# Angles and x requested from other queues, and tile 1's slot from its own comparison

## The edit

The angles are requested from ScalarE's queue, ahead of its other requests; SyncE's queue begins with x. Three one-element comparisons give tile 1's slot, need and base from the count of expert 0 before the table is computed; TensorE uses them for tile 1 and waits for the table only at tile 2. Tile 1 is turned behind the last rank, its low part is cut ahead of the table. Tile 4 is turned in the middle of tile 3's second layer rather than after tile 2's, with ScalarE's and VectorE's parts of it moved to the same step. SyncE reads the bases after its waits instead of before them.

```diff
 sync:
-            sp.dma_start(th[:, 0, :], theta.partition_broadcast(P)).then_inc(angles_in, 16)
-            sp.dma_start(th[:, 1, :], phi.partition_broadcast(P)).then_inc(angles_in, 16)
             load_pair(0)
             load_pair(1)
...
-            sp.wait_ge(table_ready, 1)
-            bases = [base_of(j) for j in range(1, 2 + len(EARLY))]
+            sp.wait_ge(second_known, 1)
+            second_base = sp.value_load(second_tile[0:1, SECOND_BASE:SECOND_BASE + 1], min_val=0, max_val=CAP - ET) + ET
...
-            for j in EARLY:
+            with sp.If(filled[1] < 1):
+                load_tile(1, second_base)
+            sp.wait_ge(table_ready, 1)
+            for j in range(2, 1 + len(EARLY)):
                 with sp.If(filled[j] < 1):
-                    load_tile(j, bases[j - 1])
-            load_tile(0, bases[-1])
+                    load_tile(j, base_of(j))
+            load_tile(0, base_of(1 + len(EARLY)))
 scalar:
+                (th[:, 0, :], theta.partition_broadcast(P), angles_in),
+                (th[:, 1, :], phi.partition_broadcast(P), angles_in),
                 (ids_i[:], itok.partition_broadcast(SUBJ), ids_in),
...
                 elif at(s, 4):
                     evict()
                     scale_out()
-                    round_rows()
                 elif at(s, 5):
+                    round_rows(4, 4)
                     scale_out()
                     round_rows()
 vector:
                 if at(s, 1):
-                    low_rows()
+                    load_meta(1, 1, 1, False)
                     split_hid()
...
                 elif at(s, 4):
                     split_hid()
                     sum_out()
-                    low_rows()
                 elif at(s, 5):
+                    low_rows(4, 4)
                     sum_out()
                     low_rows()
...
             dve.wait_ge(slots_ready, len(GROUPS))
+            nc.vector.tensor_scalar(second_tile[:, SECOND_SLOT:SECOND_SLOT + 1], carry[0:1, 0:1], float(ET), None,
+                                    ALU.is_le)
+            nc.vector.tensor_scalar(second_tile[:, SECOND_NEED:SECOND_NEED + 1], carry[0:1, 0:1], float(ET), 1.0,
+                                    ALU.is_le, ALU.add)
+            nc.vector.tensor_scalar(second_tile[:, SECOND_BASE:SECOND_BASE + 1], carry[0:1, 0:1], float(ET),
+                                    float(CAP - ET), ALU.is_le, ALU.mult).then_inc(second_known, 1)
             nc.vector.tensor_copy(pad_at[:], carry[0:1, :]).then_inc(pad_idx, 1)
             link(nc.vector.tensor_scalar(thresholds[:, 0:1], thresholds[:, 0:1], -1.0, None, ALU.add))
+            dve.wait_ge(hin_high, 2)
+            nc.vector.tensor_tensor(hin_lo[:, 1, :], hin_ps[1], hin_hi[:, 1, :], ALU.subtract).then_inc(hin_low, 1)
 tensor:
-                            def last_rank():
+                            def rank_and_next_rows():
                                 rank(len(GROUPS) - 1)
-
-                            def next_rows():
+                                turn_rows()
+
+                            def back_read():
                                 pe.wait_ge(rows_filled, PAIRS)
-                                turn_rows()
-
-                            first_layer(0, w_ready, 1, behind_first=last_rank, ahead_of_fifth=next_rows)
-                            pe.wait_ge(table_ready, 1)
+
+                            first_layer(0, w_ready, 1, behind_first=rank_and_next_rows, ahead_of_fifth=back_read)
                         else:
                             with if_real(pe, t, sure):
-                                slot = pe.value_load(table[0:1, T_SLOT, bass.ds(t, 1)], min_val=0, max_val=1)
-                                need = pe.value_load(table[0:1, T_NEED, bass.ds(t, 1)], min_val=1, max_val=E)
+                                if isinstance(t, int) and t == 1:
+                                    pe.wait_ge(second_known, 1)
+                                    slot = pe.value_load(second_tile[0:1, SECOND_SLOT:SECOND_SLOT + 1], min_val=0,
+                                                         max_val=1)
+                                    need = pe.value_load(second_tile[0:1, SECOND_NEED:SECOND_NEED + 1], min_val=1,
+                                                         max_val=2)
+                                else:
+                                    if isinstance(t, int) and t == 2:
+                                        pe.wait_ge(table_ready, 1)
...
                 elif at(s, 4):
                     first()
                     second()
-                    turn_rows()
                 elif at(s, 5):
-                    second()
+                    def fourth_rows():
+                        turn_rows(4, 4)
+
+                    second(between=fourth_rows)
                     turn_rows()
                     first()
```

More of the change, by code:

```diff
@@ L48 @@
 T_EXPERT, T_NEED, T_SLOT, T_BASE, T_SPLIT, T_LOAD, T_OTHER = range(7)
+SECOND_SLOT, SECOND_NEED, SECOND_BASE = range(3)
 LOOPED = MAXT - (MAXT - SURE + 1) % UNROLL
@@ L168, in moe_kernel @@
         full = sb("full", [1, 1 + len(EARLY)], I32)
+        second_tile = sb("second_tile", [1, 3], I32)
         total = sb("total", [1, 1], I32)
@@ L250, in moe_kernel @@
         full_known = sem("full_known")
+        second_known = sem("second_known")
         pad_idx = sem("pad_idx")
@@ L688, in step, with round_rows @@
             def step(s, u, sure):
-                def round_rows():
+                def round_rows(s=s, u=u):
                     if exists(s, 0):
@@ L1061, in step, with low_rows @@
             def step(s, u, sure):
-                def low_rows():
+                def low_rows(s=s, u=u):
                     if exists(s, 0):
@@ L1068, in low_rows @@
                                                     ALU.subtract).then_inc(hin_low, 1)
-                            if at(s, 1, 2, 3):
+                            if at(s, 2, 3):
                                 load_meta(s, i, u % UNROLL, False)
@@ L1262, in step, with turn_rows @@
             def step(s, u, sure):
-                def turn_rows():
+                def turn_rows(s=s, u=u):
                     if exists(s, 0):
@@ L1302, in first @@
                         if isinstance(t, int) and t == 0:
-                            def last_rank():
+                            def rank_and_next_rows():
                                 rank(len(GROUPS) - 1)
-                            def next_rows():
+                                turn_rows()
+                            def back_read():
                                 pe.wait_ge(rows_filled, PAIRS)
-                                turn_rows()
-                            first_layer(0, w_ready, 1, behind_first=last_rank, ahead_of_fifth=next_rows)
-                            pe.wait_ge(table_ready, 1)
+                            first_layer(0, w_ready, 1, behind_first=rank_and_next_rows, ahead_of_fifth=back_read)
                         else:
                             with if_real(pe, t, sure):
-                                slot = pe.value_load(table[0:1, T_SLOT, bass.ds(t, 1)], min_val=0, max_val=1)
-                                need = pe.value_load(table[0:1, T_NEED, bass.ds(t, 1)], min_val=1, max_val=E)
+                                if isinstance(t, int) and t == 1:
[7 more added lines that the diff above has]
+                                        pe.wait_ge(table_ready, 1)
+                                    slot = pe.value_load(table[0:1, T_SLOT, bass.ds(t, 1)], min_val=0, max_val=1)
+                                    need = pe.value_load(table[0:1, T_NEED, bass.ds(t, 1)], min_val=1, max_val=E)
                                 with pe.If(slot < 1):
@@ L1324, in second @@
                         t, i = s - 2, (u - 2) % 2
-                        slot = pe.value_load(table[0:1, T_SLOT, bass.ds(t, 1)], min_val=0, max_val=1)
+                        if isinstance(t, int) and t == 0:
+                            slot = 0
+                        else:
+                            slot = pe.value_load(table[0:1, T_SLOT, bass.ds(t, 1)], min_val=0, max_val=1)
                         pe.wait_ge(hid_low, (t + 1) * 2)
```

## The computation

```python
x = rotate(x, theta, phi)                  # groups of 4 features, by angles of the batch row
h = layernorm(x) * ln_g + ln_b             # per token
h = (h - mean_over_time) * rsqrt(var_over_time + 1e-8)
h = h * softplus(gamma(itok)) + beta(itok) # style from a small MLP
probs = softmax(h_flat @ router_w)         # 4096 tokens, 8 experts
gates, idx = top_k(probs, 2)               # normalised to sum 1
hid = relu(h_flat @ exp_w1[e] + exp_b1[e]) # 256 -> 1024
eout = hid @ exp_w2[e] + exp_b2[e]         # 1024 -> 256
out = x + sum over the two experts of gate * eout
```

## Where the time went without the edit

| | |
|---|---|
| time, median of 3 runs | 555.41 us (555.16 to 556.09) |
| the profiled execution: its time, its span | 554.16 us, 552.6 us |
| TensorE (PE) busy | 501.8 us, 91% |
| VectorE (DVE) busy | 344.6 us, 62% |
| granted TensorE clock, 110 to 124 us and 124 to 160 us | 0.88 and 1.00 |
| TensorE busy in 124 to 160 us, in 160 to 396 us | 35.70 us, 236.00 us |
| GpSimd's scatters (L502) | back to back at 1.28 us when not slowed, from before 82 us to 137.6 us |
| tile load `got`, 265 KB, request to landing | median 3.1 us |
| other requests to landing: itok (at 1.00 us), emb (1.44), hyp_b1 (2.49), all from ScalarE's queue | 2.7, 5.0, 6.8 us |

### Its profile

One profiled execution on the slowest core, in us unless ns is written; L12 is line 12 of the kernel. 1 busy time (PEld: TensorE's weight loads), 2 busy tenths in 40 slices (PEclk: granted clock), 3 DMA queues, 4 the chain that ended last, 5 costly groups with the idle time before them and its releaser, 6 DMA issues.

```text
span 552.6 us, 12345 instructions
## 1 busy us (share of the span) xinstructions
PE 501.8 (91%) x3417; PEld 466.5 (84%) x3418; DVE 344.6 (62%) x885; ACT 268.9 (49%) x573; POOL 297.6 (54%) x276
## 2 busy tenths in 40 slices
PE   0586868699999999999999999999999999999992
PEld 0485758699999999999999999999999999999991
DVE  4988899877544676465637654666456664655641
ACT  4698967323335444544453445434444445445330
POOL 3114778787542872776257543872377327742233
PEclk9999999989999999999999999999999999999996
DMA  4897553266863074217420733073314522142122
GB/s 117 248 379 225 185 196 108 104 183 190 216 118 48 23 207 65 39 51 188 68 38 20 209 48 48 22 212 53 52 25 161 107 39 42 31 61 31 20 27 35
DMA packets 42019, 58.55 MB, mean 106 GB/s; under 512 B 5520, under 2 KB 35600, under 8 KB 41840
## 3 DMA queue, kind: packets, MB, share of 16 engines
q0 software_dynamic: 18208, 35.27, 28.2%
q1 hardware_dynamic: 23440, 22.65, 14.1%
q10 hardware_dynamic: 320, 0.04, 0.0%
HBM read 32.40 MB, written 25.55 MB: 105 GB/s over the span
## 4 chain that ended last, share of the span: by engine, by line
PE 63%; DVE 15%; ACT 9%; issue 6%; POOL 3%; ACTq 1%; DVEq 1%; DMA 1%; POOLq 0%; SPq 0%
PE ps L1295 30%; PE ps L1333 20%; PE ps L1335 10%; POOL wts L550 3%; PE ps L1273 2%; DVE st L858 1%; ACT h_t L621 1%; DVE hid_hi L1083 1%; ACT z L608 1%; DVE st_t L865 1%; ACT hid L708 1%; ACT xr L598 1%; DVE y_raw L1096 1%; DVE y_raw L1099 1%; DMA th<-in_condB_phi_dram 1%
## 5 line engine op out<-in xcount | busy, mean ns | idle before, releaser
L1295 PE MATMUL ps<-hin_hi,wts 128*128 128x256 f32 x1184 | 221.4, 285 | 5.2 <-issue 4.9
L1333 PE MATMUL ps<-wts,hid_hi 128*128 x592 | 210.4, 395 | 0.0
L533 POOL DMA_INDIRECT out_dram<-y,dest x74 | 118.3, 1599 | 150.4 <-ACT y L721 134.7
L1295 PEld LDWEIGHTS ps<-hin_hi,wts 128*128 128x128 f32 x1184 | 186.2, 190 | 6.1 <-issue 5.3
L1295 PE MATMUL ps<-hin_lo,wts 128*128 128x256 f32 x592 | 167.0, 282 | 0.0
L1335 PE MATMUL ps<-wts,hid_lo 128*128 x592 | 165.9, 280 | 0.0
L708 ACT ACTIVATE hid<-ps,b 128x256 f32<-128x256 f32 x296 | 112.9, 489 | 65.9 <-DVE dest L1055 51.7
L1333 PEld LDWEIGHTS ps<-wts,hid_hi 128*128 128x128 f32 x592 | 111.1, 188 | 25.3
L721 ACT ACTIVATE y<-y_raw,gate 128x256 f32<-128x256 f32 x74 | 37.6, 510 | 155.8 <-DVE y_raw L1099 149.2
L1295 PEld LDWEIGHTS ps<-hin_lo,wts 128*128 128x128 f32 x592 | 112.8, 191 | 0.0
L1335 PEld LDWEIGHTS ps<-wts,hid_lo 128*128 128x128 f32 x592 | 111.2, 188 | 0.0
(11 more groups left out here) (182 smaller groups left out, 367.5 us busy)
## 6 DMA issues: line engine op xcount, KB each, us to landing
stage<-in_L_cond_exp_w_dram POOLq DMA_DIRECT2D x14, 1024.0 KB
got<-sent_rows SPq DMA_DIRECT2D x37, 265.0 KB, 3.1
xin<-in_x_dram SPq DMA_DIRECT2D x8, 512.0 KB, 5.8
out_dram<-xr SPq DMA_DIRECT2D x8, 512.0 KB, 3.4
sent_rows<-pad_rows SPq DMA_DIRECT2D x10, 265.0 KB, 5.0
out_dram<-y,dest POOLq DMA_INDIRECT x74, 4.1
hid<-in_L_cond_exp_w_dram POOLq DMA_DIRECT2D x1, 1024.0 KB, 8.9
first_w<-in_L_cond_exp_w_dram POOLq DMA_DIRECT2D x1, 1024.0 KB, 11.2
```

Source lines behind the costliest of these rows:

```text
L533: nc.gpsimd.indirect_dma_start(out=out, out_offset=bass.IndirectOffsetOnAxis(ap=dest[:, i, r:r + 1], axis=0), in_=y[:, i % 2, r, :], in_of ...
L1295: last = nc.tensor.matmul(hid_ps[:, k // 2, (k % 2) * ET:(k % 2 + 1) * ET], wts[:, off:off + P], part[:, i, tokens], start=(c == 0 and w = ...
L1333: nc.tensor.matmul(y_ps[r], hid_hi[:, i, tokens], w_sides[:, bass.ds(slot, 1), :, cols], start=(k == 0), stop=(k == FC - 1), skip_group_ch ...
```

## Forecast, written ahead of the run

The prediction took tile 3's rows, behind GpSimd's scatters, to bind the gain, with TensorE full afterwards and the start counting in full: 555.4 - 0.7 (tile 3) - 0.3 (start) = 554.4 us, range 552.3 to 556.2.

## Measured

Slower: a run takes 0.59% more time than it did.

The change made the kernel slower: 559.13 us in the median of 19 runs against 556.09 us of before in the same session, a ratio of 1.0059 (95% interval 1.0042 to 1.0075). That is 3.0 us between the medians, about 3.3 us by the ratio. Executions of one and the same kernel spread by several us: after from 555.6 to 563.2 us, before from 554.2 to 559.4. So the traces differ by 6.6 us, more than the medians.

What follows compares the result with a forecast made beforehand.

Steps and rivals of the forecast that it cites:

- now beside x: At the start: the angles leave ScalarE's queue at about the same time as before; 0.3 us gained, uncertain by 1 us.
- the strongest way to slower: At the start: x's megabyte, now ahead, makes the angles take 6.8 us, landing at 8.2; time 556.7 us; slower 0.14.
- x was not what ScalarE waited for: At the start: the angles landed at 6.2 us, and ScalarE was not waiting for x.
- its slow case: At the start: angles landing at 8.2 us behind x's megabyte, giving a time of 556.7 us.
- the 0.7 us gain: At tile 3: 0.4 us until its rows are there, plus 0.3 us no longer waited for its low half.
- From there TensorE is full and keeps the lead: After tile 3's turn: TensorE has no more waits, so the 0.7 us gained lasts.
- TensorE's 4.56 us of idle time: Before tile 1's first layer: the wait for VectorE's table goes; tile 1 follows tile 0 at about 106 us.
- hid_lo would then make it wait about 2.5 us: Before tile 0's second layer: both halves of hid_lo stay behind the table, ending at 114.15; the wait becomes 2.5 us.
- tile 3's rows would take back the rest: At tile 3: rows requested at 129.09 us are there at 132.2; its turn, at 132.60, gains at most 0.4 us.
- The 6.3 us named for the case that the rows did not bind: Tile 1's region: if rows did not bind, the whole 6.3 us would show, giving 549 us; chance 7 in 100.
- the low clock: Tile 1's first layer: took 7.25 us instead of 5.63 to 5.7 because the clock granted from 110 to 124 us was 0.88.
- moving tile 4's turn costs nothing: In tile 3's second layer: moving tile 4's turn there costs nothing.

## Afterwards

### Why the prediction was wrong

The main cause of the measured slowdown is that the angles arrive 2.2 us later, because x's requests now go out ahead of them. The front of the change alone, without the rework of tile 1, took 1.0056 times the kernel before (1.0036 to 1.0077); the whole change 1.0059. With x held back until the angles had landed, the second angle took 3.4 us instead of 6.9 and the front's ratio was 0.9996 (0.9970 to 1.0021); in the whole change the same line brought 1.0059 down to 1.0025 (1.0003 to 1.0046). What then remains is the rework of tile 1, which was to gain and showed no gain.

*The front: the step that failed.* The prediction put the angles, requested from ScalarE's queue "now beside x", at 0.3 us gained, give or take 1. Their request time was right (1.47 us against 1.42), but they landed at 8.36 instead of 6.20 us: 2.2 us lost. The trace of before had the warning: the first angle, asked for at 0.96 us and so 0.9 us ahead of x, took 2.6 us; the second, 0.5 us ahead of x, 4.8. With x asked for first, the two took 5.2 and 6.9. Being on another queue than x did not shield them here. The prediction named this as the strongest way to slower, with a landing at 8.2 us, and gave slower 0.14. That x was not what ScalarE waited for was right, so asking for it earlier could bring nothing.

*The size of a late front: also too small.* The prediction let a front 2 us late cost 2 us; its slow case was 556.7 us, 1.3 us above before with the 0.7 us gain taken off. The front alone cost 0.56%, about 3.1 us. In its trace, of an execution 3.7 us above its median, the front is 2.1 us late, tile 3 is requested 3.9 us late (133.02 against 129.09 us), TensorE is granted a clock of 0.63 in the 3 us behind that wait, and it waits 2.29 us more near 165 us, where it had no wait before, behind adds to the output that ScalarE waits for. So the step "From there TensorE is full and keeps the lead" failed too: the whole change has such a wait of 3.09 us. In the unchanged kernel the adds were just in time; in the whole change they were issued 3.3 us later, and the second took 9.9 us to land instead of 6.7, with GpSimd's request for 2 MB of weights ahead of it. With that load moved behind the adds it took 5.5 us and TensorE's wait was gone from the trace, but the ratio, 1.0045 (1.0021 to 1.0069), doesn't settle what it costs in the usual run.

*The rework of tile 1: the first waits came as forecast, the gain did not.* That TensorE's 4.56 us of idle time would go, that hid_lo would then make it wait about 2.5 us, and that tile 3's rows would take back the rest was right: tile 1's first layer follows tile 0's with no gap, and the waits measured 2.47 and 2.85 us. The 6.3 us named for the case that the rows did not bind was too much by the prediction's own account: in the kernel before, tile 0's second layer started at 117.9 us, and it could not start before hid_lo ended at 114.15, which leaves 3.8 us. Nor did the low clock go with the idle time: it came behind the new wait for hid_lo, at 0.58 from 117 to 120 us, and slowed tile 0's second layer instead of tile 1's first. The term of 0.7 us gained assumed that tile 3 would be requested at 129.09 us as before. With the rework and the old front it was requested at 131.00 us, TensorE waited 3.23 us, and the clock granted after that wait was 0.74 and 0.69 in two stretches of 3 us that had 1.00 before. Instead of a gain the rework showed ratios of 1.0024 (0.9998 to 1.0049) with the old front and 1.0025 (1.0003 to 1.0046) with x held back: by both a small loss, though the first interval just reaches no change. That moving tile 4's turn costs nothing was not tested by itself.

*What goes with the late request, seen but not tested.* The last scatter that tile 3 needs, the 56th of 64, comes in two kinds in the eight traces. In three (before, and two of the front with x held) it started 0.03 us ahead of a hid_hi row of VectorE, took 0.97 us, and SyncE requested tile 3 3.8 to 3.9 us after its start. In the other five it started 0.5 us into a hid_lo row, took 1.55 or 1.56 us, and the request followed 4.6 to 6.2 us after its start. GpSimd and VectorE of the kernel before, timelines, and of the kernel after:

```profile
125.16 0.97 POOL L502 DMA_INDIRECT sent_rows<-rows,slot_u  x1 [0.30 <-issue]
...
125.19 0.69 DVE L1083 CAST hid_hi<-hid 128x1024 fp32r<-128x1024 f32 x1
125.92 1.23 DVE L1085 TENSOR_TENSOR hid_lo<-hid,hid_hi 128x1024 fp32r<-128x1024 f32 x1
126.44 1.55 POOL L502 DMA_INDIRECT sent_rows<-rows,slot_u  x1 [0.30 <-issue]
```

```profile
126.32 1.23 DVE L1091 TENSOR_TENSOR hid_lo<-hid,hid_hi 128x1024 fp32r<-128x1024 f32 x1
126.83 1.56 POOL L506 DMA_INDIRECT sent_rows<-rows,slot_u  x1 [0.30 <-issue]
```

Before, the scatter that falls into hid_lo (126.44) is the next one, which tile 3 doesn't need. Both halves of the change shift scatters against VectorE's splits, and in their traces either was enough for the last needed scatter to fall into one. That would explain why the parts don't add (0.56% and 0.24% alone, 0.59% together); no run isolates it, and the traces speak against it as the whole cause: with the weight load moved the scatter fell into hid_lo too, yet the request followed after 4.6 us; and the very last scatter of the whole change, which met no hid_lo row and ran for 0.97 us, still took 5.87 us to land, against 3.6 us in a trace of the front with x held. The Trainium skill (SBUF — State Buffer, Who interferes with whom) states that a VectorE instruction with two SBUF inputs contends with a GpSimd instruction that reads SBUF. The traces agree as far as the scatter's own length goes: 1.55 us for a scatter that starts in the middle of hid_lo, which has two such inputs, against 0.97 us. A scatter that started inside a hin_lo row of 0.69 us, which has one input in PSUM, took 0.97 us as well (at 122.25 us in the trace of before). The rest of the delay until the request, up to 1.8 us, is not explained by it.

### What to carry to other kernels

Look at whether a small request that heads a chain is in flight before the large ones are asked for. Here a queue of its own did not protect it, and what told was how long it took with and without large traffic beside it. When an engine's wait is removed, look for the next thing that it will wait for and whether that has any slack: here the rows of tile 3 had 0.4 us, and a lead of several us was spent standing still, in several traces at the price of the clock afterwards.

### What the runs showed of the hardware

Two 8 KB requests on ScalarE's queue took 2.7 and 3.4 us to land with none of SyncE's requests for x under way, and 5.3 and 6.9 us when 1 MB had been asked for on SyncE's queue at 0.96 us.

TensorE's granted clock after waits for tile 3's rows, as a mean over 3 us of its two levels (0.50, which is 1.2 GHz, and 1.00, which is 2.4 GHz): after 3.23 us, with the rework alone, it was 0.74 and 0.69; after 2.96 us, with the front alone, 0.63 in the first full stretch; after 2.85 us in the whole change and 3.28 us in the whole change with x held, 1.00. A wait of 2.47 us for hid_lo, behind 11 us of work without a gap, was followed by 0.58. So the length of the wait alone does not tell.
